# Patch embedding in f32 products in place of f16 halves

### Which function is being tuned?

```python
def _L0_tok_ref(x, freq_weight_h, freq_weight_w, proj_w, proj_b, cls_token, position_embeddings):
    # x (64, 3, 224, 224), 16x16 patches, N = 196, D = 192
    xp = x.reshape(B, C, nH, P, nW, P).transpose(0, 1, 2, 4, 3, 5).reshape(B, C, N, P, P)
    xf = jnp.fft.rfft2(xp, norm='ortho').real
    xf = xf * freq_weight_h[:, None] * freq_weight_w[None, :]
    x_proj = xf.transpose(0, 2, 1, 3, 4).reshape(B, N, C * P * PW) @ proj_w.T + proj_b
    return jnp.concatenate([cls, x_proj], axis=1) + position_embeddings

h = _L0_tok_ref(x, ...)                    # embedding
h = h + _L0_attn_ref(_layernorm(h), ...)   # state-space mix: causal convolution of each channel over 197 tokens
h = h + _L0_ffn_ref(_layernorm(h), ...)    # shared expert and 2 of 8 routed experts
```

### What does the change do?

All products of the embedding are in f32. The folded pixels in area, the weights w32 and the single pixels as they come from DRAM are TensorE's operands; each token tile takes one product per colour and one for the single pixels, over all 128 rows, with weights that are zero outside the group's rows. The position rows come in by a product of an identity with add, 384 columns, at the start of each image. The casts, the low halves and their tiles are gone. ACT evicts each tile, DVE only takes the statistics, and the last group's normalisation is shared by ACT and DVE. There are nine slots of pixel loads, not six, and a group's loads wait for the tokens of the group three earlier. The powers are spread over eight steps, the tap products stand in groups 8 to 13, and the taps are stored in two parts; half of the six early Toeplitz tiles are loaded before the last token.

```diff
-NX = 18
-NSLOT = 6
+NX = 6
+NSLOT = 9
+NH = 3
...
-        w_hi = sb("w_hi", [ROWS, C + 1, D], F16)
-        w_lo = sb("w_lo", [ROWS, C, D], F16)
-        w_x = sb("w_x", [ROWS, D], F16)
-        signs = sb("signs", [ROWS, 2])
+        w32 = sb("w32", [ROWS, C + 1, D])
+        w_of = sb("w_of", [ROWS, QG, D])
+        ident = sb("ident32", [HALF, HALF])
+        signs = sb("signs", [ROWS, QG])
...
+                        if c == 0:
+                            sp.wait_ge(s["tokens_ready"], GI * (g - NSLOT // C + 1))
+                        sp.wait_ge(s["folded"], n - NSLOT + 1)
+                        load_pixels(sp, io, x_in, xa, xb, g, c)
...
+            taps_rows(ready, NCG, "taps_rest")
+            sp.wait_ge(s["tokens_ready"], GI * (KG + NK))
+            sp.wait_ge(s["uc_ready"], 1)
+            sp.dma_start(u[HALF:HALF + 1, 0], uc[0:1].unsqueeze(1).to_broadcast([1, B, D])).then_inc(s["out_done"], 16)
+            sp.dma_start(resid.rearrange("(b l) d -> l b d", l=SEQ)[0:1],
+                         hc[0:1, :].unsqueeze(1).to_broadcast([1, B, D])).then_inc(s["out_done"], 16)
+            sp.wait_ge(s["taps_out"], 16 * (2 + CG))
+            for n, tile in enumerate(toeplitz_slots(area)):
+                if n == NEARLY // 2:
+                    sp.wait_ge(s["tokens_ready"], GI * NG)
+                load_toeplitz(sp, taps, tile, n, early_in[n])
...
-            def split(g):
-                for c in range(C):
-                    n = C * g + c
-                    act.wait_ge(s["folded"], n + 1)
-                    if g >= 2 and c == 0:
-                        act.wait_ge(s["tokens_ready"], GI * (g - 1))
-                    nc.scalar.copy(xh[g % 2][:, c], xa[n % NSLOT][:]).then_inc(s["xh_ready"], 1)
-
-            def rest_high(m):
-                act.wait_ge(e_in[m % 2], 16 * (m // 2 + 1))
-                nc.scalar.copy(eh[m % 2][:], xe[m % 2][:]).then_inc(s["eh_ready"], 1)
+            def evict(g):
+                i = g % NH
+                if g >= NH:
+                    act.wait_ge(s[f"h_out{i}"], 32 * (g // NH))
+                    act.wait_ge(s["u_ready"], g - NH + 1)
+                    act.wait_ge(s["stats_ready"], g - NH + 1)
+                for m in range(GI):
+                    act.wait_ge(s["tokens_ready"], GI * g + m + 1)
+                    nc.scalar.mul(h[i][:, m].rearrange("p k d -> p (k d)"), ps[0:HALF, GI * (g % 2) + m, 0:2 * D],
+                                  1.0 / SCALE).then_inc(s["h_ready"], 1)
...
+            act.wait_ge(s["loaded_c"], 48)
+            nc.scalar.copy(ident[:], consts["ident"][0:HALF, 0:HALF])
             act.wait_ge(s["wps_ready"], 1)
-            nc.scalar.copy(w_hi[:].rearrange("p (i c) e -> p i (c e)", i=2), psw).then_inc(s["whi_ready"], 1)
+            nc.scalar.copy(w32[:].rearrange("p (i c) e -> p i (c e)", i=2), psw).then_inc(s["w_ready"], 1)
+            act.wait_ge(s["w_ready"], 1)
+            for j in range(QG):
+                last = nc.scalar.mul(w_of[:, j], w32[:, C], signs[:, j:j + 1])
+            last.then_inc(s["w_ready"], 1)
             for step in range(NG + 3):
-                if step < NG and step % QG == 0:
-                    rest_high(step // QG)
-                if step < NG:
-                    split(step)
-                if 0 <= step - 2 < NG:
-                    store(step - 2)
                 if 0 <= step - 3 < NG:
                     normal(step - 3)
-                if 0 <= step - 2 - KG < NK:
-                    taps_out_of(step - 2 - KG)
+                if 0 <= step - 1 < NG:
+                    evict(step - 1)
+                if 0 <= step - 1 - KG < NK:
+                    taps_out_of(step - 1 - KG)
+                if 0 <= step - 2 < NG - 1:
+                    store(step - 2)
+                if step == NG:
+                    store(NG - 1)
+                    act.wait_ge(s["taps_rest"], 16 * CG)
+                    taps_first()
...
-            def low(g):
-                for c in range(C):
-                    n = C * g + c
-                    pool.wait_ge(s["xh_ready"], n + 1)
-                    nc.gpsimd.tensor_tensor(xl[g % 2][:, c], xa[n % NSLOT][:], xh[g % 2][:, c],
-                                            ALU.subtract).then_inc(s["xl_ready"], 1)
...
+                    pe.wait_ge(s["w_ready"], 2)
+                    pe.wait_ge(s["add_ready"], 1)
+                if j == 0:
+                    pe.wait_ge(e_in[e % 2], 16 * (e // 2 + 1))
+                pe.wait_ge(s["folded"], C * g + C)
                 for m in range(GI):
                     bank = GI * i + m
                     if g >= 2:
                         pe.wait_ge(s["h_ready"], GI * (g - 2) + m + 1)
                     if m == 0 and KG <= g - 2 < KG + NK:
                         pe.wait_ge(s["kf_ready"], g - 1 - KG)
-                    if m == 0 and g == KG:
-                        pe.wait_ge(s["powers_ready"], 1)
+                    nc.tensor.matmul(ps[0:HALF, bank, 0:2 * D], ident[:], add[:].rearrange("p k d -> p (k d)"),
+                                     start=True, stop=False, skip_group_check=True)
                     for k in range(2):
                         out = ps[0:HALF, bank, k * D:(k + 1) * D]
                         t = slice((2 * m + k) * HALF, (2 * m + k + 1) * HALF)
                         for c in range(C):
-                            nc.tensor.matmul(out, xh[i][:, c, t], w_hi[:, c], start=(c == 0), stop=False)
-                            nc.tensor.matmul(out, xh[i][:, c, t], w_lo[:, c], start=False, stop=False)
-                            nc.tensor.matmul(out, xl[i][:, c, t], w_hi[:, c], start=False, stop=False)
-                        last = nc.tensor.matmul(out, es[g // QG % 2][p, t], w_x[p], start=False, stop=True)
+                            nc.tensor.matmul(out, xa[(C * g + c) % NSLOT][:, t], w32[:, c], start=False, stop=False,
+                                             skip_group_check=True)
+                        last = nc.tensor.matmul(out, xe[e % 2][:, t], w_of[:, j], start=False, stop=True,
+                                                skip_group_check=True)
                     if KG <= g < KG + NK:
+                        if m == 0 and g == KG:
+                            pe.wait_ge(s["powers_ready"], 1)
                         last = tap_products(g, m)
                     last.then_inc(s["tokens_ready"], 1)
...
-            def low_rows(m):
-                dve.wait_ge(s["eh_ready"], m + 1)
-                if m >= 2:
-                    dve.wait_ge(s["tokens_ready"], GI * QG * (m - 1))
-                nc.vector.scalar_tensor_tensor(out=es[m % 2][:], in0=eh[m % 2][:], scalar=signs[:, 1:2],
-                                               in1=xe[m % 2][:], op0=ALU.mult, op1=ALU.add).then_inc(s["es_ready"], 1)
-
             def finish(g):
-                i = g % 2
-                if g >= 2:
-                    dve.wait_ge(s[f"h_out{i}"], 32 * (g // 2))
-                    dve.wait_ge(s["u_ready"], g - 1)
-                for m in range(GI):
-                    dve.wait_ge(s["tokens_ready"], GI * g + m + 1)
-                    nc.vector.scalar_tensor_tensor(
-                        out=h[i][:, m].rearrange("p k d -> p (k d)"), in0=ps[0:HALF, GI * i + m, 0:2 * D],
-                        scalar=1.0 / SCALE, in1=add[:].rearrange("p k d -> p (k d)"),
-                        op0=ALU.mult, op1=ALU.add).then_inc(s["h_ready"], 1)
+                i = g % NH
                 dve.wait_ge(s["h_ready"], GI * (g + 1))
...
+            fold(0)
+            dve.wait_ge(s["wps_ready"], 1)
...
             for at in range(NG + 2):
-                if at < NG:
+                if 0 < at < NG:
                     fold(at)
-                    if at % QG == 0:
-                        low_rows(at // QG)
+                chain(at)
                 if 0 <= at - 2:
                     finish(at - 2)
-                chain(at)
+            g = NG - 1
+            dve.wait_ge(s["nb_ready"], NG)
+            for n in range(GI, 2 * GI):
+                last = nc.vector.tensor_scalar(u[0:HALF, n % 2, GI * g + n // 2], h[g % NH][:, n // 2, n % 2],
+                                               rs[g % NH][:, n], nb[g % NH][:, n], ALU.mult, ALU.add)
+            last.then_inc(s["u_ready"], 1)
...
```

More of the change, by code:

```diff
@@ L53 @@
 RW = SKIP + 1 + HALF + TC
-AREA = max(2 * NSLOT * GT, NPATCH * DQ)
+AREA = max(12 * GT, NPATCH * DQ)
 NEARLY = AREA // (CG * TC)
@@ L120, in dft_constants @@
     for c in range(C):
[L121 to L124, removed]
+        for k, p in enumerate(rest):
+            for j in range(QG):
+                fx[:, c, RQ * j + c * 2 + k] = col(p)
     fa = fa.reshape(2, FCH, ROWS).transpose(1, 0, 2)
@@ L127, in dft_constants, with pixel_slots, load_pixels @@
     return np.ascontiguousarray(fa, np.float32), np.ascontiguousarray(fx, np.float32)
-def pixel_slots(area):
-    at = [area[:, n * GT:(n + 1) * GT] for n in range(2 * NSLOT)]
+def pixel_slots(area, spare):
```

(174 more changed lines are left out.)

49 lines of the change are left out of this document (11 added, 38 removed).

### What does the profiler show before the change?

How to read it: one execution, slowest core, us unless ns; L and a number is a source line. 1 busy time by engine, 2 the same in 40 slices (tenths; PEclk the granted TensorE clock), 3 DMA queues, 4 the chain that set the end, 5 groups by cost and what they waited for, 6 DMA issues and landing times. The chain is left out here.

```text
span 1223.3 us, 26464 instructions
## 1 busy us (share of the span) xinstructions
PE 1050.1 (86%) x8823; PEld 726.6 (59%) x8824; DVE 934.5 (76%) x2719; ACT 587.0 (48%) x1091; POOL 746.7 (61%) x762
## 2 busy tenths in 40 slices
PE   2765899877459999899999999699999999983997
PEld 2544777676426666566666666456666666651654
DVE  6999999722258878798888877568888888872987
ACT  1022556632255555556555554156665665651332
POOL 1354888600027877778777786238888788874553
PEclk9878899978779999999999999899999999996999
DMA  6453888897799543545433321634444444434997
GB/s 225 158 179 117 310 282 283 206 247 137 184 203 216 151 125 95 135 124 132 102 99 80 102 70 51 200 93 135 138 137 128 145 134 140 147 101 136 311 300 234
DMA packets 213328, 198.60 MB, mean 162 GB/s; under 512 B 69744, under 2 KB 192146, under 8 KB 212942
## 3 DMA queue, kind: packets, MB, share of 16 engines
q1 hardware_dynamic: 179064, 144.88, 42.4%
q0 software_dynamic: 19488, 39.17, 9.4%
q10 hardware_dynamic: 14646, 12.87, 4.2%
HBM read 123.58 MB, written 74.41 MB: 162 GB/s over the span
## 5 line engine op out<-in xcount | busy, mean ns | idle before, releaser
L1643 POOL DMA_INDIRECT parts<-unit_yu,unit_token x208 | 225.5, 1084 | 59.8 <-issue 59.2
L1206 POOL DMA_INDIRECT routed<-rows_w,slot x198 | 216.4, 1093 | 66.9 <-issue 66.9
L450 PE MATMUL ps<-w_hi,spare 128*98 128x192 f16 x384 | 105.9, 276 | 51.6 <-POOL spare L372 51.6
L1388 DVE SCALAR_TENSOR_TENSOR hf<-psu,sg 128x512 f32<-128x512 f32 x120 | 82.8, 690 | 72.8 <-PE psu L1041 46.6
L1056 PE MATMUL pso<-ffn_w_hi,hh 128*128 128x192 f16 x480 | 118.7, 247 | 19.7 <-DVE hl L1393 15.0
L372 POOL TENSOR_TENSOR spare<-area,spare 128x784 f16<-128x784 f32 x48 | 89.7, 1896 | 75.1 <-ACT spare L319 75.1
L1129 ACT ACTIVATE sg<-psg 128x512 f32<-128x512 f32 x120 | 71.8, 599 | 128.2 <-PE psg L1041 128.2
L1041 PE MATMUL psg<-xt,ffn_w_hi 128*128 128x512 f16 x360 | 118.9, 385 | 0.0
L1056 PE MATMUL pso<-ffn_w_hi,hl 128*128 128x192 f16 x480 | 118.6, 247 | 0.0
L1056 PE MATMUL pso<-ffn_w_lo,hh 128*128 128x192 f16 x480 | 118.5, 247 | 0.0
L1041 PE MATMUL psu<-xt,ffn_w_hi 128*128 128x512 f16 x360 | 117.4, 381 | 0.0
(11 more groups left out here) (246 smaller groups left out, 3156.4 us busy)
## 6 DMA issues: line engine op xcount, KB each, us to landing
unit_xu<-routed SPq DMA_DIRECT2D x53, 392.0 KB
area<-in_xa_dram SPq DMA_DIRECT2D x48, 392.0 KB, 4.6
area<-in_xb_dram SPq DMA_DIRECT2D x48, 392.0 KB, 5.8
end_part<-parts SPq DMA_DIRECT2D x48, 384.0 KB, 5.6
resid<-spare ACTq DMA_DIRECT2D x32, 294.0 KB
hin<-resid SPq DMA_DIRECT2D x24, 384.0 KB
yin<-mixed SPq DMA_DIRECT2D x96, 96.0 KB
area<-taps SPq DMA_DIRECT2D x12, 600.2 KB
```

Of the source, the lines that this page charges most:

```text
L450: nc.tensor.matmul(out, xh[i][:, c, t], w_hi[:, c], start=(c == 0), stop=False)
L1206: nc.gpsimd.indirect_dma_start(out=routed[:, :], out_offset=bass.IndirectOffsetOnAxis(ap=slot[q][:, k, t:t + 1], axis=0), in_=rows_w[q][:, ...
L1388: nc.vector.scalar_tensor_tensor(out=hf[i][:], in0=psu[:, i], scalar=1.0 / SCALE, in1=sg[i][:], op0=ALU.mult, op1=ALU.mult).then_inc(s["hf ...
L1643: nc.gpsimd.indirect_dma_start(out=parts[:, :], out_offset=bass.IndirectOffsetOnAxis(ap=token[q][:, k:k + 1], axis=0), in_=y[q][:, k, :], ...
```

### How fast was the old version?

| | before |
|---|---|
| time, median of 3 | 1224.81 us (1224.16 to 1232.61) |
| profiled execution | 1225.26 us, span 1223.3 us |
| TensorE busy | 1050.1 us (86%) |
| DVE busy | 934.5 us (76%) |
| ACT busy | 587.0 us (48%) |
| POOL busy | 746.7 us (61%) |
| granted TensorE clock, mean | 0.94 |

### Faster or slower?

The edit cost 1.6% of the run time.

The changed kernel took 1247.99 us (median of 10 runs, 1242.37 to 1251.05) against 1229.68 us for the kernel before in its runs beside it: a ratio of 1.0156, 95% interval 1.0127 to 1.0186, about 19 us slower. One of the ten runs of the kernel before took 2159.86 us and is left out of the ratio. The profiled execution took 1245.87 us, with a span of 1244.1 us (before: 1223.3 us).

What follows compares the result with a forecast made beforehand. The prediction took TensorE's f32 products to set the pace of the embedding: 1225 us, plus 15 for a later last token, minus 2.5 in the gap before the mix, about 1238 us, range 1225 to 1252.

Steps and rivals of the forecast that it cites:

- f32 columns cost four times f16 columns, 0.335 us per product, 214 us for 64 images: Embedding on TensorE: 192 f32 columns take 0.333 to 0.35 us, an image 3.35 us, 64 images 214 us.
- The reading from the weight products at half clock (0.667 us): First weight product: six calls took 4.00 us, 0.667 us per 192 columns, taken as half rate after TensorE had been idle.
- The reading from the mix: Mix: two pairs of f32 calls, 196 and 98 columns, took 0.55 us at full clock, used to price f32 products.
- TensorE ran its first f16 products in stretches between waits for the casts: Embedding before the change: 29 products in the 5 us from 35 us, read as stretches between waits for the casts.
- Start at 21 us, slow clock 5 us, tap products 14 us, last token at 254 us: Embedding: 21 + 214 + 14 + 5 puts the last token near 254 us instead of 239.4, 15 us later.
- DVE, ACT and the loads fit under TensorE's pace: Embedding: ACT, DVE and loads stay under 13.4 us per group of four images, so TensorE sets the pace.
- The gap between the last token and the mix gives back 2 to 3 us: Before the mix: sharing the last group and loading three Toeplitz tiles beforehand cut 2 to 3 us from 10.91 us.
- Later stages are untouched: After the embedding and the gap: the change was expected to leave the later stages as they were.
- On the other side, with 0.32 us per product, hidden tap products and 6 us gained in the mix, 1223 us: Strongest opposing case: four cycles per f32 column, 205 us in all, taps hide, mix gains 6 us, ending at 1223 us.

### Why was the prediction too low?

The main cause of the slowdown, the largest of three parts, is that TensorE now sets the pace of the embedding and has half as much work again: the last token came 9.6 us later, of 20.8 us between the two traces (against traces of two close relatives of the kernel before it is 5 to 6 us). The other parts are the gap behind the last token (5.6 us) and a longer mix (5.5 us). Each image took 2.16 us of f16 products and takes 3.25 us of f32 products, since an f32 product of 192 columns takes 0.325 us and a run of ten f16 ones 1.08. Over 64 images that is 208 us instead of 138 at full clock. Before, TensorE had room: within the embedding it stood idle for 35 us, and ran at half clock after pauses, while DVE, ACT and POOL folded, cast and subtracted (3.04 us busy of the 10 from 80 us). That room, and a start 15 us earlier, pay for most of the 70 us. That the columns set the length was shown by taking some away: with the position product alone in two f16 products, nothing left out, the last token came 17.3 us earlier and the kernel took 1228.13 us, a ratio to the kernel before of 0.9995 in place of 1.0156. The gap and the mix stayed long in that kernel (16.7 and 77.7 us).

- *f32 columns cost four times f16 columns, 0.335 us per product, 214 us for 64 images.* Right, and a little high: 0.325 us, 208 us. The reading from the weight products at half clock (0.667 us) was sound. The reading from the mix was not as it stood: two pairs of 196 and 98 columns are 588 columns, 1.0 us at 0.325 us per 192, and they took 0.55 us. It gives about the right price only if the two pairs, whose results go to different halves of the rows in PSUM, are counted as one.
- *TensorE ran its first f16 products in stretches between waits for the casts.* A wrong reading without effect on the sum. In the 5 us from 35 us TensorE was busy throughout; there were only 29 products because they stood 0.16 us apart and not 0.083. The first wait within the embedding began at about 47 us.
- *Start at 21 us, slow clock 5 us, tap products 14 us, last token at 254 us.* The start came at 19.9 us. The first image took 5.85 us, so the half pace cost 2.6 us; the granted clock of that window reads 1.00 all the same. An image with tap products takes 4.02 us against 3.25, so they cost 24 x 0.77 = 18.5 us. So the products were overrated by 6 us, the start and the slow clock by 3.5 together, and the tap products underrated by 4.5. The last token came at 249.1 us: the sum of these terms was 5 us too large.
- *DVE, ACT and the loads fit under TensorE's pace.* Right for the kernel as it is: not one idle stretch. DVE is close behind, busy for about 98% from 60 to 120 us, and without the position product it held the first half back: the last token moved by 25.5 us and not by 41.
- *The gap between the last token and the mix gives back 2 to 3 us.* This step failed. The gap grew from 10.9 to 16.6 us. The prediction counted the normalisation shared with DVE, and not that ACT had also been given the loads of the first taps ahead of its last normalisations and the class rows' stores behind them. It stood idle for 7.25 us. With these issues on SyncE again the gap was 12.3 us and the ratio 1.0090; the kernel before with the late order had 15.3 us and 1.0061. Both directions agree: some 4 us of gap are the order on ACT's queue. The savings that were counted on did not show either: with no Toeplitz tile loaded beforehand the gap was 17.0 us, only 0.5 us longer, and with the issues back on SyncE it was still 1.4 us above the 10.9 of the kernel before. The Trainium skill says in DMA: Bandwidth & Descriptors, Issuing engines are not separate DMA queues, that issuing from several engines only saves the sequencer's time to initiate the DMA; here that time is what counts, 3.57 us for the four loads, and it had been moved to an engine with work to do from SyncE, which issued nothing in the last 13.9 us before the last token.
- *Later stages are untouched.* Half right. From the first load behind the mix to the end both traces have 894 us. The mix itself took 5.5 us longer, and it was longer in all six kernels with the f32 embedding (73.8 to 77.7 us) than in all four without (68.7 to 71.7 us). Neither the order of slots, nor the size of the changed input, nor the two-part store of the taps, nor the early tiles explain it. It is measured, and its cause is open.
- *On the other side, with 0.32 us per product, hidden tap products and 6 us gained in the mix, 1223 us.* The terms add up to less than that: 21 + 205 + 5 = 231 us for the last token is 8 us earlier, and with the 6 us the time is about 1211 us. Only its first term came true (0.325 us).

The sum that was forecast is +13 us, and about +19 was measured (20.8 between the traces): 5 too many before the last token, 8 too few in the gap, 5 too few in the mix. That the miss is not larger is luck: the error before the last token covered part of the 13 us behind it. The kernel before had a median of 1229.7 us in the ten runs, 5 above the 1224.8 that the forecast started from, so the whole time was missed by 10 us.

### What carries over to other kernels?

Price a change of type by columns on the engine that will set the pace afterwards, at the spacing of back-to-back products, and check how much of the added work lies in the engine's present waits. List for each engine's queue what stands between the last result of a stage and the next stage's start, DMA issues too: an engine with work there should issue nothing that an idle one can. If an experiment changes data that steer a later stage, compare its trace up to that stage and not its total.

### What did the runs show of the hardware?

- The granted clock of a window doesn't show the first pace: from 20 to 25 us it reads 1.00 and the first image took 5.85 us against 3.25 for the second. In the kernel before the window from 35 to 40 us reads 1.00 as well, with f16 products 0.16 us apart and not 0.083.
- f16 products can stand in an accumulation group with f32 ones: the two position products of 384 f16 columns took 0.33 us, the f32 one 0.65.
- Two pairs of f32 products with 64 rows of result each, one pair for the lower and one for the upper half of the rows in PSUM, took 0.55 us at full clock, about half of what their 588 columns cost one after another at 0.325 us per 192 (an estimate, 1.0 us). That they ran side by side is the likely reading; no run took them apart.
- DMA engines can be 97% busy at 219 GB/s and 96% busy at 249 GB/s on loads of the same shape, in two kernels that differ in what ran ahead of them.
- Runs of the kernel before range from 1221.02 to 1235.02 us in most cases, and the traces of two close relatives (other slot order, larger signs array) have the last token at 243 us and not 239. Differences of 4 us in one trace are no finding by themselves; those in the gap count because two opposite changes show them and the ratios move with them.
